# Working the first four samples in two quarters up to the second expert, and the last two experts of the second half by quarters, in a fused network of three parts on one core

**Profile.** One profiled execution on the slowest core, in us unless ns is written; L12 is line 12 of the kernel. 1 busy time (PEld: TensorE's weight loads), 2 busy tenths in 40 slices (PEclk: granted clock), 3 DMA queues, 4 the chain that ended last, 5 costly groups with the idle time before them and its releaser, 6 DMA issues.

```text
span 151.5 us, 1975 instructions
## 1 busy us (share of the span) xinstructions
PE 137.9 (91%) x596; PEld 96.1 (63%) x596; DVE 90.8 (60%) x312; ACT 92.0 (61%) x154; POOL 21.6 (14%) x34
## 2 busy tenths in 40 slices
PE   7499998999969999999999979999999999999900
PEld 7247556997635666666667858888887687654500
DVE  1457296999941645784256974693675443952193
ACT  3055157849537575558799798999998482430100
POOL 2000022000220420123302020220220002310020
PEclk9999999999999999999999999999999999999975
DMA  3999930000007722422834099924444204050002
GB/s 34 222 417 434 422 168 0 4 0 0 0 4 244 173 37 39 69 40 66 263 53 69 8 253 254 232 70 90 98 91 94 69 0 69 2 138 4 0 0 69
DMA packets 6731, 16.30 MB, mean 108 GB/s; under 512 B 1032, under 2 KB 1456, under 8 KB 6336
## 3 DMA queue, kind: packets, MB, share of 16 engines
q1 hardware_dynamic: 4384, 12.15, 24.2%
q0 software_dynamic: 1904, 3.42, 13.5%
q10 hardware_dynamic: 432, 0.60, 1.2%
HBM read 12.18 MB, written 0.57 MB: 84 GB/s over the span
## 4 chain that ended last, share of the span: by engine, by line
PE 72%; DVE 15%; issue 4%; DMA 3%; POOL 2%; ACT 2%; ACTq 0%; DVEq 0%; POOLq 0%
PE bank L1171 16%; PE bank L1149 9%; PE bank L1153 8%; PE bank L1150 8%; PE bank L1166 4%; PE bank L1168 4%; PE bank L1167 4%; PE bank L1051 4%; DMA wl<-w_l 3%; DVE n_st L704 3%; POOL n_inv L430 2%; PE bank L1182 2%; PE bank L1175 2%; PE bank L1189 1%; DVE branch L912 1%
## 5 line engine op out<-in xcount | busy, mean ns | idle before, releaser
L545 ACT ACTIVATE w2m<-bank,wsm 128x512 f32<-128x512 f32 x48 | 32.8, 685 | 20.7 <-PE bank L1153 19.4
L1149 PE MATMUL bank<-hsh,w1h 128*128 128x512 f32 x64 | 35.0, 546 | 1.3 <-DVE w1l L689 1.3
L1153 PE MATMUL bank<-hsl,w1h 128*128 128x512 f32 x64 | 25.3, 395 | 0.0
L1150 PE MATMUL bank<-hsh,w1l 128*128 128x512 f32 x64 | 25.2, 394 | 0.0
L1171 PE MATMUL bank<-w2m,w2raw 128*128 128x512 f32 x48 | 24.2, 592 | 0.0
L878 DVE TENSOR_TENSOR hidl<-w2m,hidh 128x1024 fp32r<-128x1024 f32 x12 | 14.7, 1224 | 14.6 <-ACT hidh L549 14.6
L549 ACT ACTIVATE hidh<-bank,wsm 128x512 fp32r<-128x512 f32 x32 | 21.8, 681 | 0.0
L1149 PEld LDWEIGHTS bank<-hsh,w1h 128*128 128x128 f32 x64 | 12.0, 188 | 9.3 <-issue 7.3
L1150 PEld LDWEIGHTS bank<-hsh,w1l 128*128 128x128 f32 x64 | 12.1, 189 | 6.7 <-issue 5.3
L430 POOL TENSOR_TENSOR n_inv<-n_v,expo 128x4 f32<-128x4 f32 x7 | 7.2, 1025 | 53.9 <-DVE n_v L713 53.9
L478 ACT ACTIVATE branch<-bank,colt 128x512 f32<-128x512 f32 x10 | 6.9, 687 | 12.9 <-PE bank L1051 10.6
(11 more groups left out here) (172 smaller groups left out, 207.2 us busy)
## 6 DMA issues: line engine op xcount, KB each, us to landing
xb<-gates_all SPq DMA_DIRECT2D x8, 256.0 KB, 3.6
cg<-gates_all SPq DMA_DIRECT2D x8, 256.0 KB, 3.7
branch<-z POOLq DMA_DIRECT2D x7, 256.0 KB, 4.5
w1raw<-w SPq DMA_DIRECT2D x1, 1536.0 KB, 12.5
w2raw<-w SPq DMA_DIRECT2D x1, 1536.0 KB, 15.5
branch<-x POOLq DMA_DIRECT2D x6, 256.0 KB, 4.0
rot<-rot_all SPq DMA_DIRECT2D x1, 1536.0 KB, 7.8
wsm<-w_small SPq DMA_DIRECT2D x1, 730.0 KB, 8.2
```

Source lines behind the costliest of these rows:

```text
L545: ins = A_(chunk(hid, n), src, ACT.Relu, bias=b)
L1149: M(o, w1h[w][:, cs], flat(hsh, g), start=True, stop=False)
L1150: M(o, w1l[w][:, cs], flat(hsh, g), start=False, stop=False)
L1153: M(o, w1h[w][:, cs], flat(hsl, g), start=False, stop=True).then_inc(hid_mm, 1)
```

**Old kernel.**

| what | before |
|---|---|
| time, median of 3 runs | 153.69 us |
| time of the profiled execution | 153.42 us |
| its span | 151.5 us |
| PE busy | 137.9 us (91%) |
| ScalarE busy, VectorE busy | 92.0 us (61%), 90.8 us (60%) |
| GpSimd busy | 21.6 us (14%) |
| PE share of the chain that ended last | 72% |
| VectorE share of that chain | 15% |
| line 1149, hidden product | 35.0 us, 64 of mean 546 ns |
| line 1171, output product in f32 | 24.2 us, 48 instructions of mean 592 ns |
| line 1166, output product in fp32r | 12.7 us, 32 of mean 398 ns |
| line 430, inverse root on GpSimd | 7.2 us, 7 of mean 1025 ns |

**Task.**

```python
# 1: three small MLPs (the choice by c), residual, layernorm
out_nr  = gelu(x @ w1_nr  + b1_nr)  @ w2_nr  + b2_nr
out_tsr = gelu(x @ w1_tsr + b1_tsr) @ w2_tsr + b2_tsr
out_sr  = gelu(gelu(x @ w1_sr + b1_sr) @ w2_sr + b2_sr) @ w3_sr + b3_sr   # w1_sr is 128 x 256
x = layernorm(x + pick(c, out_nr, out_tsr, out_sr)) * gamma + beta
# 2: style network and mixture of 8 experts, 2 used per token, all 8 computed
h = layernorm(x) * ln_g + ln_b
h_norm = (h - mean_over_tokens(h)) * rsqrt(var_over_tokens(h) + 1e-08)
hyp = relu(subj_emb[subject_ids] @ hyp_w1 + hyp_b1) @ hyp_w2 + hyp_b2
gamma, beta = split(relu(hyp @ sty_w1 + sty_b1) @ sty_w2 + sty_b2)
h = h_norm * (softplus(gamma) + 1e-08) + beta
combine = normalised top-2 of softmax(h @ router_w), else 0
hid  = relu(h @ exp_w1[e] + exp_b1[e])          # 128 -> 512, e = 0..7
x = x + sum_e combine[e] * (hid @ exp_w2[e] + exp_b2[e])
# 3: adapter by domain (128 -> 32 -> 32 -> 128), residual, layernorm, rotation by theta and phi
```

**Modification.** The first half is worked in two quarters of two samples (`FRONT`) through the first network, all normalisations and the first two experts; the chunks are listed in `CHUNKS`, 80 instead of 64. The second half's branch products move from the front into the loop behind chunk 7. In the last two experts of the second half, slots 14 to 17 are quarters, and their gated outputs go to the adapter as further matmuls instead of a sum on VectorE. The style network's products come earlier on every queue. Loads are reordered: the small weights are split in two loads, and the column table is loaded by GpSimd's queue. The root of the third normalisation of the first half moves from VectorE to GpSimd. All lines are not shown.

```diff
-SLOTS = ((0, 0), (0, 1), (0, 2), (0, 3), (0, 4), (1, 0), (1, 1), (0, 5),
-         (1, 2), (0, 6), (1, 3), (0, 7), (1, 4), (1, 5), (1, 6), (1, 7))
+FRONT = ((0, 2), (2, 4), (4, 8))
+SLOTS = ((0, 4, 0), (0, 4, 1), (0, 4, 2), (0, 4, 3), (0, 4, 4), (4, 8, 0), (4, 8, 1), (0, 4, 5), (4, 8, 2), (0, 4, 6),
+         (4, 8, 3), (0, 4, 7), (4, 8, 4), (4, 8, 5), (4, 6, 6), (4, 6, 7), (6, 8, 6), (6, 8, 7))
-LAG = 4
-DIRECT = (AT[0, NE - 1], AT[1, NE - 2], AT[1, NE - 1])
+def chunks():
+    for lo, hi in FRONT[:2]:
+        for s in range(2):
+            for c in range(FC):
+                yield s, c, lo, hi, lo + s, c * (hi - lo) * T, (lo - SLOTS[s][0]) * T
+    for s in range(2, NS):
+        lo, hi, e = SLOTS[s]
+        for c in range(FC):
+            if hi - lo == G:
+                yield s, c, lo, hi, 2 * s + c // 2, c % 2 * GT, 0
+            else:
+                yield s, c, lo, hi, 14 + s, c * (hi - lo) * T, 0
+def early(n):
+    return 7 if n < 24 else 4
...
             sp.dma_start(intb[:], ints.partition_broadcast(P)).then_inc(ld_int, 16)
-            for g in range(NG):
-                sp.dma_start(xf[:, half[g]], x_feat[:, half[g]]).then_inc(ld_xf[g], 16)
-            sp.dma_start(wsm[:], w_small).then_inc(ld_small, 16)
-            sp.dma_start(cst[:], consts).then_inc(ld_small, 16)
+            at = W_COLS["down"][0]
+            sp.dma_start(wsm[:, 0:at], w_small[:, 0:at]).then_inc(ld_style, 16)
+            sp.dma_start(cst[:], consts).then_inc(ld_cst, 16)
+            sp.dma_start(xf[:, half[1]], x_feat[:, half[1]]).then_inc(ld_xf[1], 16)
...
             act.wait_ge(ld_col, 16)
-            gelus(0)
-            first_high(0)
-            gelus(1)
-            first_high(1)
+            for f, n in GELU_ORDER[0:10]:
+                gelu(f, n)
             bring_in(ACT.Exp)
             act.wait_ge(style_pre, 1)
             A_(gexp[:], gabs[:], ACT.Exp, scale=-1.0).then_inc(style_exp, 1)
             act.wait_ge(style_exp, 1)
             A_(gln[:], gexp[:], ACT.Ln, bias=1.0).then_inc(style_ln, 1)
+            bring_in(ACT.Gelu)
+            first_high(0)
+            for f, n in GELU_ORDER[10:15]:
+                gelu(f, n)
+            styled(0)
+            first_sum(0)
+            first_high(1)
             bring_in(ACT.Exp)
-            first_sum(0)
-            styled(0, range(2, G), hs_part)
-            first_high(2)
...
+            style_factors(0, q0)
             first_low(0)
             split_styled(0)
             first_low(1)
+            q1 = second_stats(1)
+            biased(4, 8)
+            normed(1, q1)
+            masked(4, 8)
+            q1 = turned_stats(1)
...
+            style_factors(1, q1)
+            first_low(2)
+            split_styled(1)
             best_logits(0)
             combine(0)
...
+            done = 0
+            for n in range(NCH):
+                hidden(n)
+                while done <= n - early(n):
+                    output(done)
+                    done += 1
                 if n == 5:
+                    to_features(1)
+                if n == 7:
+                    while done < 8:
+                        output(done)
+                        done += 1
+                    branch_parts(2)
+                    branch_rest(2)
+                    route(0)
+                if n == 15:
+                    while done < 14:
+                        output(done)
+                        done += 1
                     turn_gates(0)
-                if n == 10:
-                    to_features(1)
+                if n == 24:
+                    to_features(2)
...
+                if n == 77:
+                    pe.wait_ge(out_added[1], 16 * 6)
+                    adapter_down(4, 6, x2T[1][:, 0:2 * T], last=False)
+                    pe.wait_ge(out_gated, NS - 2)
+                    adapter_down(4, 6, gated[(NS - 4) % NRING][:, 0:2 * T], first=False, last=False)
+                    adapter_down(4, 6, gated[(NS - 3) % NRING][:, 0:2 * T], first=False)
+                if n == 78:
+                    token_rows(4, 6, x2T[1][:, 0:2 * T])
+                    token_rows(4, 6, gated[(NS - 4) % NRING][:, 0:2 * T], first=False)
+                    token_rows(4, 6, gated[(NS - 3) % NRING][:, 0:2 * T], first=False)
+            adapter_up(4, 6, 2)
+            while done < NCH:
+                output(done)
+                done += 1
+                if done == NCH - 2:
+                    pe.wait_ge(out_gated, NS - 1)
+                    adapter_down(6, 8, x2T[1][:, 2 * T:], last=False)
+                    adapter_down(6, 8, gated[(NS - 2) % NRING][:, 0:2 * T], first=False, last=False)
+            token_rows(6, 8, x2T[1][:, 2 * T:])
+            token_rows(6, 8, gated[(NS - 2) % NRING][:, 0:2 * T], first=False)
             pe.wait_ge(out_gated, NS)
-            last = gated[(NS - 1) % NRING]
-            adapter_down(1, last, first=False)
-            token_rows(1, last, first=False)
-            adapter_up(1)
+            last = gated[(NS - 1) % NRING][:, 0:2 * T]
+            adapter_down(6, 8, last, first=False)
+            token_rows(6, 8, last, first=False)
+            adapter_up(6, 8, 3)
```

More of the change, by code:

```diff
@@ L45 @@
 NRING = 4
-LAG = 4
-DIRECT = (AT[0, NE - 1], AT[1, NE - 2], AT[1, NE - 1])
+def chunks():
[10 more added lines that the diff above has]
+                yield s, c, lo, hi, 14 + s, c * (hi - lo) * T, 0
+CHUNKS = tuple(chunks())
+NCH = len(CHUNKS)
+NU = CHUNKS[-1][4] + 1
+SLOT_END = [max(n for n in range(NCH) if CHUNKS[n][0] == s) + 1 for s in range(NS)]
+USE_END = [max(n for n in range(NCH) if CHUNKS[n][4] == u) + 1 for u in range(NU)]
+LAST_USE = [max(s for s in range(NS) if SLOTS[s][2] == e) for e in range(NE)]
+L0_ORDER = ((0, 0), (0, 1), (0, 2), (0, 3), (1, 0), (1, 1), (0, 4), (1, 2), (1, 3), (1, 4),
+            (2, 0), (2, 1), (2, 2), (2, 3), (2, 4))
+L0_BANK = (0, 1, 2, 3, 5, 0, 6, 1, 2, 3, 0, 1, 2, 3, 0)
+GELU_ORDER = ((0, 0), (0, 1), (0, 2), (0, 3), (0, 4), (1, 0), (1, 1), (1, 2), (1, 3), (1, 4),
+              (2, 0), (2, 1), (2, 2), (2, 3), (2, 4))
 assert G * T == 512
@@ L238, in flat @@
             return t3[:, gs[g], :].rearrange("p b n -> p (b n)")
-        gates = [gates01[:, half[0]], gates01[:, half[1]], flat(cg, 0), flat(cg, 1)]
+        gates = [gates01[:, half[0]], flat(cg, 0), gates01[:, half[1]], flat(cg, 1)]
         gated = [flat(z, 0), flat(x1, 0), flat(z, 1), flat(x1, 1)]
@@ L382, in load_gates @@
             def load_gates(s):
-                g, e = SLOTS[s]
+                lo, hi, e = SLOTS[s]
                 if s >= NRING:
                     sp.wait_ge(out_gated, s - NRING + 1)
-                sp.dma_start(gates[s % NRING],
-                             gates_all[e:e + 1, half[g]].partition_broadcast(P)).then_inc(ld_gates[s % NRING], 16)
+                sp.dma_start(gates[s % NRING][:, 0:(hi - lo) * T],
+                             gates_all[e:e + 1, cols_of_tokens(lo, hi)].partition_broadcast(P)
+                             ).then_inc(ld_gates[s % NRING], 16)
             def spread_rotation():
@@ L458, in _ @@
             pick_adapters()
-            for s in range(4, 13):
-                if s not in DIRECT:
+            for s in range(4, LAST_SUMMED):
+                if s != LAST_OF_FIRST:
                     add_out(s)
-            inverse_root(n4, 0)
-            add_out(13)
-            inverse_root(n4, 1)
+            inverse_root(n4, 0, 4)
+            add_out(LAST_SUMMED)
+            inverse_root(n4, 4, 6)
+            inverse_root(n4, 6, 8)
         @block.scalar
@@ L474, in bring_in, with gelu @@
                 A_(table_in[:, 1:2], table_in[:, 0:1], func)
-            def gelu(unit, out_ap, bias):
+            def gelu(f, n):
+                lo, hi = FRONT[f]
+                unit = L0_ORDER.index((f, n))
+                g, cols = within_half(lo, hi)
                 act.wait_ge(l0_mm, unit + 1)
[L478 to L482, removed]
+                A_((h1a, h1b, hn, ht, h2)[n][:, g, cols], bank[L0_BANK[unit]][:, 0:(hi - lo) * T], ACT.Gelu,
+                   bias=col((C_B1SRA, C_B1SRB, C_B1NR, C_B1TSR, C_B2SR)[n])).then_inc(l0_act, 1)
             def first_high(e):
@@ L500, in first_sum, with styled, normed @@
                 A_(x2T[g], bank[START_BANK][:], ACT.Copy).then_inc(x2T_init, 1)
[L502 to L510, removed]
+            def styled(f):
+                lo, hi = FRONT[f]
+                act.wait_ge(style_mul, f + 1)
+                for b in range(lo, hi):
+                    ins = A_(hs[:, b, :], turned_part(b), ACT.Identity, bias=addT[:, b:b + 1], scale=mulT[:, b:b + 1])
+                ins.then_inc(hs_ready, 1)
+            def normed(lo, hi):
                 act.wait_ge(nmr_ready, 1)
-                for b in range(g * G, (g + 1) * G):
+                for b in range(lo, hi):
                     ins = A_(z[:, b, :], x1[:, b, :], ACT.Identity, bias=nmr[:, b:b + 1], scale=n2.inv[:, b:b + 1])
-                ins.then_inc(z_ready[g], 1)
```

(198 more changed lines are left out.)

403 lines of the change are left out of this document (191 added, 212 removed).

**Predicted.** TensorE was taken to bound the kernel once the experts start, so only its waits could be gained. The sum 0.4 - 1.5 + 0.6 = -0.5 us, with 0.3 us for smaller waits -0.8 us, gave 152.9 us, range 150.8 to 155.3 us.

**Outcome.** Run time went up by 1.4%.

The changed kernel took 155.57 us (median of 4 runs, 155.35 to 156.67), the kernel before 153.68 us (153.4 to 153.82); the ratio is 1.014, with a 95% interval of 1.009 to 1.0189. The profiled execution took 155.59 us, with a span of 153.8 us against 151.5 us. In the later sessions the runs of the kernel before lay at three levels (near 151.8, 153.5 and 154.8 us), which no trace here explains, while those of each variant lay within 0.5 us of one another (apart from two runs of the last one, at 155.13 us and, with a granted clock of 0.563, at 238.19 us), so the variants are compared with one another by their medians, and their traces by times on the same landmark.

A forecast was written before the change was run, and what follows sets the result against it.

The forecast's parts named there:

- the front 0.4 us behind: Before the experts' full chunks: the point reached at 44.1 us before is reached at about 44.5 us, 0.4 us slower.
- new waits of 0.6 us in the middle: Before the third slot's output and the second half's first hidden product: 0.3 to 1.5 us, entered as 0.6 us.
- 1.5 us gained in the tail: Around the last output product: about 4.5 us less behind it, 3.0 us more TensorE work ahead, so minus 1.5 us.
- 0.3 us for smaller waits that go: In the front: an estimate of 0.3 us gained from smaller waits that go.
- The early start: In the front: quarters let the experts start at about 28 us instead of 33.3 us, given back by 44.5 us.
- the one I named: In the middle: first half's gates come some 8 us later, since routing waits for chunk 7 and the branch products.
- 4.5 us less behind the last output product: In the tail: two samples instead of four halve TensorE's products, VectorE's row products, statistics and last rows; about 4.5 us less.
- 3.0 us more ahead of it: In the tail: x2T and gated rows enter the adapter as separate operands, 3.9 us of TensorE against 0.9 us.
- The strongest way to the other side: First chunks: VectorE and ScalarE fall 2 to 3 us behind, as gates or second half's rows come late; 155 us.

The follow-up runs named there:

- the last one: Against the changed kernel: the two order changes in the middle together with whole last experts in the second half; 153.26 us (median of all 10 runs).

**Why the prediction was wrong.**

The forecast was 152.9 us, slightly faster; the kernel took 155.57 us against 153.68 us. It was built as a sum: the front 0.4 us behind, new waits of 0.6 us in the middle, 1.5 us gained in the tail, and 0.3 us for smaller waits that go. The last term can't be told apart in the traces.

**The main cause of the loss: three waits of TensorE that the new order of the queues makes.** With two orders undone in the middle (the first output gated before the row that waits for GpSimd's root, the second half's transposes ahead of four output products) the kernel took 154.19 us, 1.38 us less. With the adapter's up product of samples 4 and 5 moved behind two output products it took 154.77 us, 0.80 us less. With both it took 153.34 us, 2.23 us less, level with the kernel before (ratio 0.9998, 0.997 to 1.0027). So the loss is these waits, and the two edits add; what the two middle orders are worth one by one was not run. The work that is left, quarters, operands and all, is neither a gain nor a loss: with the middle orders undone and the last experts whole again the kernel took 153.26 us, within the noise of the same.

**The early start was right, and rightly said to be given back for the most part.** The first hidden product was forecast at about 28 us; it came at 27.67 us, from 33.22 us. ScalarE's queue set it, with two table loads of 1.28 us. The closeness is in part luck: the style rows were ready by 18.77 us, not at 19.6 us, and the fifth gelu then waited 1.00 us for TensorE, a wait that the sum did not have. The Trainium skill, page "ScalarE: Activation LUTs", section "What ACT_TABLE_LOAD costs", gives 1283 ns for a load and a drain of about 1380 ns with it, 2.66 us for every switch. The trace agrees with the load (1.28 us) and shows no such drain: the load at 20.52 us is followed by the next activation at 21.81 us. By the page's sum the start would have been estimated 2.8 us later. At the first full chunk (46 us) the changed kernel was 0.6 us ahead where 0.4 us behind was forecast: the relus started at 29.62 us, not 30.5 us, and the second quarter's transposes at 31.40 us, not about 32.4 us.

**The waits in the middle were named but sized too small.** They were forecast at 0.3 to 1.5 us, 0.6 us in the sum. They are 0.94 us for the gated output and 0.68 us for the styled rows, 1.62 us together. From 0.6 us ahead, the changed kernel is 1.34 us behind when the first half's token rows start (121.06 us against 119.72 us); the forecast had it 0.7 us behind there, 0.4 + 0.6 - 0.3 us. The cause was also not the one I named: not that routing and so the gates come late. With the order of two VectorE instructions changed, the gating started 1.03 us earlier with no wait, so the gates were there. It stood behind a row that waited 0.90 us for GpSimd's root, which took 1.38 us at this place.

**The step that failed is the tail.** It was forecast as a gain of 1.5 us: 4.5 us less behind the last output product, and 3.0 us more ahead of it. It is a loss of 0.96 us by the trace, 2.5 us from the forecast, the largest miss of the sum, and the run confirms it: with the last experts whole again the kernel took 154.54 us, 1.03 us less.

Behind the last output the gain is 3.7 us, not 4.5 us. Two samples halve the products and rows, but not the steps between. From the start of the last gating to the last statistics it takes 2.72 us (145.65 to 148.37 us) against 4.06 us (139.65 to 143.71 us). Two paths end there at once: on VectorE the quarter before still needs its rows turned and finished, 2.2 us from 146.13 to 148.34 us, and TensorE's last up product ends at 148.33 us. VectorE's rows alone hold it nearly as long: with expert 6 left out of the sums of samples 4 to 7, TensorE's up product ended 0.2 us ahead of the statistics, and they still started 2.61 us behind the start of the last gating.

Ahead of the last gating the cost is 4.7 us, not 3.0 us. The products themselves are 1.41 + 1.34 + 0.71 + 0.98 = 4.44 us where 3.9 us were forecast, and 3.55 us more than the 0.89 us before. The forecast does not part its 3.9 us, so which product it had too short stays open. Then there is the wait of 0.65 us that the sum lacked altogether; the 0.46 us that are left of the 4.66 us are in no single row. The up product needs ScalarE's gelu, and that gelu stands behind the relus of all chunks in ScalarE's queue, while TensorE's queue has the up product ahead of two output products that could run. Moving it behind them gave 0.80 us.

That the operands cost TensorE's time was right: with expert 6 left out of the sums of samples 4 to 7 the kernel took 154.10 us, 1.47 us less than the changed kernel, of the 1.75 us that four pieces hold. Three of them come back in full (1.30 us); the fourth lies for the most part in the shadow of VectorE's rows.

**The chances** were 0.40 for slower. The strongest way to the other side was put at 155 us, with VectorE and ScalarE 2 to 3 us behind in the first chunks. Late rows of the second half did come about in the middle, but the loss up to the first half's token rows is 1.34 us. That 155 us lies near the measured time is luck: the tail's 0.96 us were not in it.

**What to carry to other kernels.**

When work is cut finer so that it can start earlier, TensorE's sum stays at best and only its waits can be gained, so list each engine's queue in order around the cut and look for every instruction that is ready, or wanted soon, but stands behind one that waits or could come later. Here three such places cost 2.2 us, all that the kernel lost, and moving a few calls gave it back. Halving the last stage's size gives back less than half its time (here 3.7 us of 11.85 us), since the hops between engines stay and the part before still has work on the same engine; and operands that enter as extra matmuls instead of a sum are paid in full wherever TensorE is busy.

**What the hardware showed that was not expected.**

Chunks of 256 columns cost half of those of 512, so no weight load shows at the smaller size. In the chain of the changed kernel the quarter chunks follow one another every 0.78 us, hidden product in three fp32r passes and output product in f32:

```profile
129.34 0.43 PE bank L1238 x2
130.12 0.43 PE bank L1238 x2
```

For full chunks the kernel before has 1.55 to 1.56 us from one to the next:

```profile
129.77 0.86 PE bank L1171 x2
131.32 0.86 PE bank L1171 x2
```

ScalarE's relus don't halve: 128x256 took 0.47 us where 128x512 took 0.69 us. The 32 small ones hold 13.8 us, and the 16 that they replace would hold 11.0 us at the 0.685 us of the kernel before: 2.8 of the 4.9 us by which ScalarE's busy time rose. One table load more is another 1.28 us.

GpSimd's root took 0.69 to 0.74 us on two columns and 1.01 to 1.04 us on four, with the exception of the one near 51.5 us. It took 1.38 us in the changed kernel and in each of its six variants. It is the one root that runs while VectorE splits a weight (`w1l`, 51.38 to 52.06 us); whether that is why was not tested.
